# Weighting of the values in column tiles of the matrix engine, blocks padded by pair of heads

**Profile.** How to read it: one execution, slowest core, us unless ns; L and a number is a source line. 1 busy time by engine, 2 the same in 40 slices (tenths; PEclk the granted TensorE clock), 3 DMA queues, 4 the chain that set the end, 5 groups by cost and what they waited for, 6 DMA issues and landing times.

```text
span 1072.9 us, 19385 instructions
## 1 busy us (share of the span) xinstructions
PE 976.0 (91%) x5398; PEld 770.3 (72%) x5399; DVE 417.0 (39%) x1223; ACT 494.4 (46%) x1700; POOL 259.1 (24%) x361
## 2 busy tenths in 40 slices
PE   6799999995799999999999977999999899999980
PEld 4599899994566766666676655999899666676660
DVE  4367777774321111111111146777976300000002
ACT  2587777781122222222222235888889432323320
POOL 4224343332000000000000052566653100000015
PEclk9599999997799999999999985999999899999995
DMA  9800000000820000110002000553110151101103
GB/s 302 347 2 25 24 21 21 21 20 20 333 75 29 29 29 29 31 37 29 29 29 83 15 20 21 188 205 117 41 33 17 70 210 32 37 29 39 64 20 117
DMA packets 27118, 76.30 MB, mean 71 GB/s; under 512 B 5216, under 2 KB 16736, under 8 KB 23616
## 3 DMA queue, kind: packets, MB, share of 16 engines
q1 hardware_dynamic: 19440, 54.88, 13.9%
q0 software_dynamic: 7632, 20.85, 5.5%
HBM read 56.84 MB, written 18.87 MB: 71 GB/s over the span
## 4 chain that ended last, share of the span: by engine, by line
PE 64%; issue 10%; POOL 10%; ACT 7%; DVE 6%; DMA 2%; POOLq 0%; DVEq 0%; ACTq 0%; SPq 0%
PE bank L843 18%; PE bank L878 18%; PE bank L558 13%; PE bank L851 8%; ACT arena L967 5%; PE bank L683 4%; POOL rows L480 3%; POOL arena L548 1%; PE bank L662 1%; POOL rstd L441 1%; POOL rstd L472 1%; DVE nmax L1271 1%; POOL yt L451 1%; PE bank L640 1%; PE bank L706 1%
## 5 line engine op out<-in xcount | busy, mean ns | idle before, releaser
L843 PE MATMUL bank<-arena,xtT 128*128 (+1 forms) x640 | 204.4, 463 | 0.2 <-issue 0.2
L878 PE MATMUL bank<-arena,hidT 128*128 (+2 forms) x848 | 201.3, 384 | 1.1 <-ACT hidT L1093 1.1
L878 PEld LDWEIGHTS bank<-arena,hidT 128*128 128x128 f32 (+1 forms) x848 | 157.5, 189 | 50.2 <-issue 25.4
L967 ACT ACTIVATE arena<-bank,nmax 128x154 f32<-128x154 f32 x448 | 171.7, 396 | 35.6 <-DVE nmax L1271 34.8
L558 PE MATMUL bank<-ident,arena 128*128 128x128 f32 (+2 forms) x1040 | 171.5, 294 | 15.0 <-POOL arena L467 6.3
L683 PE MATMUL bank<-arena 128*128 128x128 f32 x1280 | 171.9, 278 | 2.1 <-DVE arena L1275 2.0
L683 PEld LDWEIGHTS bank<-arena 128*128 128x128 f32 x1280 | 160.8, 193 | 4.5 <-DVE arena L1275 2.5
L534 POOL DMA_DIRECT2D ffn<-yt x63 | 34.3, 544 | 510.4 <-DVE yt L1471 502.5
L558 PEld LDWEIGHTS bank<-ident,arena 128*128 128x128 f32 (+2 forms) x1040 | 131.5, 147 | 32.3 <-issue 12.1
L843 PEld LDWEIGHTS bank<-arena,xtT 128*128 128x128 f32 x640 | 116.5, 192 | 52.6 <-issue 2.3
L1471 DVE COPY yt<-bank 128x256 f32<-128x256 f32 x63 | 26.7, 424 | 258.2 <-PE bank L878 258.2
(11 more groups left out here) (159 smaller groups left out, 1050.3 us busy)
## 6 DMA issues: line engine op xcount, KB each, us to landing
arena<-in_u SPq DMA_DIRECT2D x16, 1024.0 KB
arena<-in_w SPq DMA_DIRECT2D x9, 1408.0 KB, 13.0
xt<-rows SPq DMA_DIRECT2D x63, 128.0 KB, 2.1
ffn<-yt POOLq DMA_DIRECT2D x63, 128.0 KB, 2.3
arena<-in_w SPq DMA_DIRECT2D x9, 768.0 KB, 14.5
rows<-hidT SPq DMA_DIRECT2D x17, 128.0 KB, 5.2
X<-in_x SPq DMA_DIRECT2D x1, 1920.0 KB, 7.7
pack<-in_pack SPq DMA_DIRECT2D x2, 897.0 KB, 5.1
```

Of the source, the lines that this page charges most:

```text
L843: m = t.matmul(mG[2 * half + w][:, 0:HALF0], xtT[:, u, k, :], arena[:, bass.ds(e * base + (w * KC + k) * F0 + half * HALF0, HALF0)], start ...
L878: m = t.matmul(mY[:, 0:D], hidT[0:n, c * P:(c + 1) * P], arena[0:n, bass.ds(e * base + second_at + c * D, D)], start=c == 0, stop=c == nk - 1)
L967: m = a.activation(dst, src, ACT.Exp, bias=nmax[:, h:h + 1], accum_out=rsum[:, h:h + 1])
```

**Timings so far.**

| | before |
|---|---|
| median time of 2 runs | 1074.94 us (1074.8, 1075.08) |
| span of the profiled execution | 1072.9 us |
| PE busy | 976.0 us, 91% |
| PEld busy | 770.3 us, 72% |
| DVE busy | 417.0 us, 39% |
| ACT busy | 494.4 us, 46% |
| `weigh` matmuls (L683), whole span | 171.9 us, 1280 instructions |
| transposes of `probs` and others from the arena (L558) | 171.5 us, 1040 instructions |

**Computes.**

```python
x = x + xattn(layernorm(x), ctx)        # 16 heads of 16
x = x + moe(layernorm(x))               # layer 0: 9 experts, 704 wide
x = x + xattn_causal(layernorm(x), ctx) # 16 heads of 16
x = x + moe(layernorm(x))               # layer 1: 8 experts, 1024 wide

def xattn(q_in, ctx):
    scores = einsum('bhtd,bhcd->bhtc', q, k) / sqrt(16)
    attn = softmax(scores)              # 16 x 154 weights per token
    out = einsum('bhtc,bhcd->bhtd', attn, v)
    return out @ Wo.T + bo
```

**Modification.**

`probs`, `probsT` and `vblk` are laid out by pairs of heads: each pair's 308 columns are padded to 384, three whole blocks of 128. So there are 24 blocks instead of 20 and six groups of four to be turned and copied instead of five (DVE gets the sixth, for three each). A block then has rows of one pair only, and `weigh` takes only that pair's 32 columns of `vblk` as the stationary operand and writes 32 PSUM partitions; four calls in a row write the four different quarters of 128 partitions. The weighting is done in two runs of 12 calls instead of five of 4. As the arena gives more space to attention, four experts are loaded ahead in each layer instead of five; those left are spread over the first four steps of the expert stage.

```diff
-HW = (HH * C + P - 1) // P * P
+PW = (HP * C + P - 1) // P * P        # 384
+WP = PW // P                          # 3
+HPR = HH // HP                        # 4
+HW = HPR * PW                         # 1536
 NW = HW // P
 NG = 2 * NW // 4
...
-                    if isinstance(i, int) and EARLY[L] + i < EXP[L]:
-
-                        experts(L, EARLY[L] + i, EARLY[L] + i + 1)
+                    if isinstance(i, int) and i < 4:
+                        left = EXP[L] - EARLY[L]
+                        experts(L, EARLY[L] + left * i // 4, EARLY[L] + left * (i + 1) // 4)
...
+                    if g >= 2:
+                        pe.wait_ge(s[("probsT_even", "probsT_odd")[g % 2]], nth(L, i, 3, g // 2 - 1))
                     pe.wait_ge(s["exped"], nth(L, i, NS, last_step(g)))
                     turn(g, bT[g % 2]).then_inc(s["probsT_mm"], 1)
...
-                    for w in range(4 * g, 4 * g + 4):
-                        m = t.matmul(oacc[:, w // NW, :], vblk[:, b, w, :], probsT[:, w, :],
-                                     start=w % NW == 0, stop=w % NW == NW - 1)
-                    if g == NG - 1:
+                    n = HP * DH
+                    for r in range(WP):
+                        for j in range(HPR):
+                            w = half * NW + j * WP + r
+                            m = t.matmul(oacc[j * n:(j + 1) * n, half, :], vblk[:, b, w, j * n:(j + 1) * n], probsT[:, w, :],
+                                         start=r == 0, stop=r == WP - 1)
+                    if half == 1:
                         m.then_inc(s["pv_mm"], 1)
...
                     if here:
                         scores(i, 1, bs)
+                    if prev:
+                        probs_turned(i - 1, 2)
+                    if here:
                         scores(i, 2, bs)
-                    if prev:
-                        weigh(i - 1, 0, bp)
-                        probs_turned(i - 1, 2)
-                    if here:
                         scores(i, 3, bs)
                     if prev:
                         sums_turned(i - 1)
-                        weigh(i - 1, 1, bp)
...
                     if prev:
+                        weigh(i - 1, 0, bp)
                         probs_turned(i - 1, 3)
                     if here:
                         scores(i, 4, bs)
-                        scores(i, 5, bs)
...
-                        weigh(i - 1, 2, bp)
+                        probs_turned(i - 1, 4)
+                    if here:
+                        scores(i, 5, bs)
...
-                        probs_turned(i - 1, 4)
+                        probs_turned(i - 1, 5)
                     if here:
                         scores(i, 6, bs)
                         scores(i, 7, bs)
...
-                    if prev:
-                        weigh(i - 1, 3, bp)
                     if ahead:
                         q_turned(i + 1, 0)
                     if prev:
-                        weigh(i - 1, 4, bp)
+                        weigh(i - 1, 1, bp)
...
+                    if prev:
+                        probs_out(i - 1, 5)
```

More of the change, by code:

```diff
@@ L42, with at_of @@
 HH = H // 2
-HW = (HH * C + P - 1) // P * P
+PW = (HP * C + P - 1) // P * P
+WP = PW // P
+HPR = HH // HP
+HW = HPR * PW
 NW = HW // P
 NG = 2 * NW // 4
+def at_of(h):
+    return h % HH // HP * PW + h % HP * C
 def last_step(g):
-    half, col = divmod(4 * P * (g + 1) - 1, HW)
-    return (half * HH + min(col, HH * C - 1) // C) // HP
+    return (4 * P * (g + 1) - 1) // PW
 KR = 3
@@ L303, in v_by_head @@
                 eng.wait_ge(s["vblkT_mm"], (NB * L + 1) * NG)
-            ops.tensor_tensor(probs[:, c, 0:HH * C].rearrange("p (h c) -> p h c", h=HH),
-                              vT[:, c, b * C:(b + 1) * C].unsqueeze(1).broadcast_to((P, HH, C)),
-                              m16[:].unsqueeze(2).broadcast_to((P, HH, C)), ALU.mult
+            dst = probs[:, c].rearrange("p (j w) -> p j w", j=HPR)[:, :, 0:HP * C]
+            ops.tensor_tensor(dst.rearrange("p j (h c) -> p j h c", h=HP),
+                              vT[:, c, b * C:(b + 1) * C].unsqueeze(1).unsqueeze(1).broadcast_to((P, HPR, HP, C)),
+                              m16[:].rearrange("p (j h) -> p j h", j=HPR).unsqueeze(3).broadcast_to((P, HPR, HP, C)), ALU.mult
                               ).then_inc(s[("vt_even", "vt_odd")[c]], 1)
@@ L669, in probs_turned, with weigh @@
                         pe.wait_ge(s["qT_cp"], nth(L, i + 1, 2, 1))
+                    if g >= 2:
+                        pe.wait_ge(s[("probsT_even", "probsT_odd")[g % 2]], nth(L, i, 3, g // 2 - 1))
                     pe.wait_ge(s["exped"], nth(L, i, NS, last_step(g)))
                     turn(g, bT[g % 2]).then_inc(s["probsT_mm"], 1)
-                def weigh(i, g, b):
-                    if g % 2 == 0:
-                        pe.wait_ge(s["probsT_even"], nth(L, i, 3, g // 2))
-                    else:
-                        pe.wait_ge(s["probsT_odd"], nth(L, i, 2, g // 2))
-                    if g == 0 and later(nth(L, i) - 1):
-                        pe.wait_ge(s["oT_cp"], nth(L, i) - 1)
-                    for w in range(4 * g, 4 * g + 4):
-                        m = t.matmul(oacc[:, w // NW, :], vblk[:, b, w, :], probsT[:, w, :],
-                                     start=w % NW == 0, stop=w % NW == NW - 1)
-                    if g == NG - 1:
+                def weigh(i, half, b):
+                    if half == 0:
+                        pe.wait_ge(s["probsT_even"], nth(L, i, 3, 1))
+                        pe.wait_ge(s["probsT_odd"], nth(L, i, 3, 0))
+                        if later(nth(L, i) - 1):
+                            pe.wait_ge(s["oT_cp"], nth(L, i) - 1)
+                    else:
+                        pe.wait_ge(s["probsT_even"], nth(L, i, 3, 2))
+                        pe.wait_ge(s["probsT_odd"], nth(L, i, 3, 2))
+                    n = HP * DH
[5 more added lines that the diff above has]
+                    if half == 1:
                         m.then_inc(s["pv_mm"], 1)
@@ L747, in body @@
                         scores(i, 1, bs)
-                        scores(i, 2, bs)
                     if prev:
-                        weigh(i - 1, 0, bp)
                         probs_turned(i - 1, 2)
                     if here:
+                        scores(i, 2, bs)
                         scores(i, 3, bs)
@@ L964, in exponent @@
                         h = HP * j + k
-                        dst = probs[:, h // HH, h % HH * C:(h % HH + 1) * C]
+                        dst = probs[:, h // HH, at_of(h):at_of(h) + C]
                         src = dst if masked(L, i) else bS[j % SB][:, k * C:(k + 1) * C]
@@ L1134, in context @@
                 step_on(v.tensor_scalar(bq, bq, SCALE, None, ALU.mult), "q_bias_scaled", counts)
-                v.memset(probs[:, :, HH * C:HW], 0.0)
+                v.memset(probs.rearrange("p s (j w) -> p (s j) w", w=PW)[:, :, HP * C:PW], 0.0)
             def k_bias(L, b):
@@ L1265, in peak @@
                     if masked(L, i):
-                        at, o = h % HH * C, 2 * P - i % TB * P
+                        at, o = at_of(h), 2 * P - i % TB * P
                         dst = probs[:, h // HH, at:at + HP * C].rearrange("p (h c) -> p h c", h=HP)
```

**After the run.** Slower: a run takes 3.4% more time than it did.

The change made the kernel slower: 1112.17 us (1110.99 and 1113.35) after 1074.94 us (1074.8 and 1075.08), ratio 1.034, 95% interval 1.030 to 1.038.

The account below looks back on a forecast made before the run. Attention was taken as bound by PE; 16 x 2.6 = 42 us gained, about 4 us given back, so 1075 - 38, about 1037 us. The forecast was 1036 us, in 8 of 10 cases 1015 to 1056 us.

Parts of the forecast that it names:

- the price of the weighting on PE: Attention steps: 48 weighting instructions take 1.4 to 2.7 us in place of 5.3; PE falls by 1.5 to 3 us.
- The strongest way to the other side: Weighting: column tiles run one after the other, adding 1.5 us to each of 32 steps, 1122 us; slower by over 2%: 0.08.
- Attention is bound by PE: Attention stretches: PE sets the time, busy 94% in layer 0 and 97% in layer 1; ACT 76% and 89%.
- the terms built on it there: Gain per attention step: perhaps 1.8 us in layer 0 and 0.8 us in layer 1, summed as 16 x 2.6 = 42 us.
- The side costs: Building `vblk` and the expert not loaded ahead: about 4 us; sixth group: 0.6 us of PE, 0.68 us of DVE.
- changes of tiling: Weighting in each step: perhaps 0.6 us for the PE array to run empty at four changes.

**Why the prediction was wrong.**

The forecast was 1036 us; the kernel took 1112.2 us after 1074.9 us. The main cause: the order of the change puts a run of weighting on PE behind a wait that recurs in every step and ahead of work that a ring of dependences through all engines needs. With that one run moved ahead of the wait, and all else of the change kept, the kernel took 1080.9 us.

**What was right: the price of the weighting on PE.** The forecast was that the 48 instructions of a step would take 1.4 to 2.7 us in place of 5.3 us and that PE would be relieved by 1.5 to 3 us a step. In the trace the two runs of 24 take 0.86 us each, and PE's busy time in a step of layer 0 fell from 12.31 to 10.34 us, by 1.97 us. With 128 stationary columns the same run takes 2.84 us, so the four tiles give 3.3 times. Four instructions, one for each tile, start within 0.02 us, and the next four 0.11 us later. The Trainium skill, TensorEngine Tiling (Array Packing), Key Properties, says that different tiles can execute weight loads and matmuls in parallel; the trace agrees, with this 3.3 and these starts. The strongest way to the other side that the prediction named, tiles one after the other at 1122 us, was close to the measured 1112 us by its number alone; its mechanism did not occur, and where the tiles were in fact undone the kernel took 1210.7 us.

**What failed: "Attention is bound by PE".** This first step was taken from the busy share, 94% and 97%. PE was nearly full, but in the steady steps, those in the middle of each stage, it waited every time for the normalised rows of the next tile, 0.56 us in layer 0 and mostly 0.8 us in layer 1. Behind that wait stands a ring: normalised rows (DVE), their transposes, scores and queries (PE), exponentials (ACT), reciprocals of the softmax sums (DVE), scattering of the previous tile's rows and the scale of the next norm (POOL), the next normalised rows. It closes in 12.87 us in layer 0 and 11.85 us in layer 1. With 14 of 20 weighting calls left out of the kernel before, PE's busy time in a steady step of layer 0 fell from 12.31 to 10.24 us and the step at full clock stayed at 12.87 us; the kernel took 1079.7 us, 4.6 us more than before, as the clock then fell in 14 places. So in the steady steps, 20 of them, nothing of the relief could arrive, and the terms built on it there, 1.8 us a step in layer 0 and 0.8 us in layer 1, were zero. The premise holds for the last five steps of layer 1, which lie in the stretch of the 97% and in which PE never waited; there the calls left out gave 3 us, and some 7 us more outside the steady steps.

**What was left out, and is the main cause: the change put PE work into that ring.** It does the first of its two runs of 12 weighting calls between the transposes of the normalised rows and the scores and queries that follow, while PE idles 1.5 to 2.5 us just ahead of those transposes. From the normalised rows to the scores of the fifth pair it took 2.04 us after 1.10 us. Moved ahead of the transposes, with everything else of the change kept, the kernel took 1080.9 us in place of 1112.2 us. The reverse, one run of 1.06 us moved behind the transposes in the kernel before and nothing else changed, made it 1096.9 us in place of 1075.9 us, with the steady steps all at full clock. The prediction had no term for the new order.

In layer 1 nearly all of the 0.94 us arrives in the step (12.76 after 11.85 us). In layer 0 only 0.32 us does (13.19 after 12.87). There the query bias (DVE) starts 3.56 us after the normalised rows in both kernels, behind the second norm; what is later is the turned rows of that norm, which PE now does after queries, transposes and scores, so that ACT's cast of the queries behind their copy starts at 4.40 instead of 4.08 us. This is read from the two traces and was not tried by itself.

**What came on top: the clock.** The prediction had no term for it either. After the change the granted clock was at half, 1.2 GHz in place of 2.4, in 12 pieces of the steady steps, where it had been in none; a step of layer 0 with one takes 14.60 us in place of 13.19, and its loss falls into the ring, because the piece comes with the wait and the run behind the wait is what it slows: 1.51 us in place of 0.86 in a step of layer 1. With the first run computed twice, the extra one in the idle time, the kernel took 1101.4 us: more work, 10.8 us less. The Trainium skill, TensorE: Matmul & The Clock Gate, What's actually happening, says that "the default state is throttled, and activity releases the throttle"; the trace agrees, in that filling PE's idle time took the 12 pieces down to 2.

**The sum.** By the starts of the reciprocals in the two traces: layer 0 was 1.35 us ahead at its third; from there 13 steps grew by 12.5 us, 4.2 us of it as 13 times 0.32 us, 7.4 us more than that in the 5 steps with a piece at half clock and 0.9 us in others. In layer 1 nine steps of 0.9 us are 8 us, about 11.5 us more than that came in the same steps, mostly the 7 pieces, and 2.5 us in its last steps. With 2.3 us in the first step of layer 1 and 1.0 us between the stages this is the 36.4 us. As an estimate, order and clock are about 16 and 19 of it; they hang together, since moving the one run took most of both away.

**The side costs were small.** Building the larger `vblk` and the expert no longer loaded ahead were put at about 4 us in sum, and the sixth group's transposes and copy at 0.6 us of PE and 0.68 us of DVE a step. With the run moved ahead of the transposes all of them are still there, and the kernel is 5.7 us slower than before (1080.9 and 1075.1 us). About 2 us of that lie between the attention stages and 4 us in the second one, where 2 pieces at half clock remain; they were not separated further. The POOL stretch of the ring, 4.95 us, was read from the timelines and not shortened in a run, so what the kernel would take with a shorter ring stays open.

**What to carry to other kernels.**

An engine that is 94% busy and waits once in every step, always at the same place, need not bound the step: follow that wait around until it closes, and count relief only up to what that ring allows. Read the share step by step, too; the 97% here was a mean of steps with a wait and steps without. When work is moved in an in-order queue, put it ahead of the regular wait, not behind it; here the same run of 1 us fitted ahead of the wait and cost 21 us behind it. And an idle TensorE is not neutral: here its clock fell, and the fall slowed just what stands behind the wait.

**What was not expected of the hardware.**

- Four column tiles of 32 stationary columns, fp32, 128 columns streamed: 24 instructions in 0.86 us, 0.036 us each, against 2.84 us, 0.118 us each, with 128 stationary columns. At the borders of the run at 192.98 us the trace shows 0.17 and 0.20 us in which no weight load ran. That run holds up the next group for 0.79 us, where six times 0.109 us would be 0.65, and the transpose ahead of it for 0.20 us in place of 0.11. By this estimate the borders cost about 0.23 us a run, 0.5 us a step, close to the 0.6 us that the prediction set aside for changes of tiling.
- The clock fell to half in the middle of a steady loop in which PE was still busy 78% of the time; its longest wait in such a step was 1.5 to 2 us in layer 0. PE's busy share alone does not tell when: with the run moved ahead, PE was busy 9.43 of 11.89 us in a steady step of layer 1 (79%), and the first five of those steps saw no fall; with 14 calls left out it was 10.24 of 12.87 us in layer 0 (80%), and the clock fell nine times. The longest wait in these steps was 0.91 us in the one and 1.65 us in the other. The wait alone does not tell it either: with one run moved behind the transposes in the kernel before, PE waited 1.46 us in a step but was busy 12.14 of 13.60 us (89%), and the clock never fell in the steady steps. What makes the difference stays open.
- The changed kernel with its first run computed twice, 1568 instructions more, was 10.8 us faster (1101.4 after 1112.2 us), as the clock fell less often.
